# Attention and feed-forward over 64 turns in one pipeline: the second feed-forward product taken on the un-normalised residual, the value products in groups of two, and a new table of places

## The chip, the cores and the metric

The kernel runs on one core of one Trainium2 chip. The core has a matrix engine (TensorE, PE in the profile, with its weight loads listed as PEld), VectorE (DVE), ScalarE (ACT), GpSimd (POOL) and SyncE (SP), which here only issues DMAs. The metric is the device time of one execution in microseconds, the lower the better.

## The reference

Two blocks follow each other, with different attention weights and the same feed-forward weights. The input is 32 sequences of 256 tokens with 128 channels; attention has 16 heads of 8 channels.

```python
def _layernorm(x, axis=-1, eps=1e-05):
    m = jnp.mean(x, axis=axis, keepdims=True)
    v = jnp.var(x, axis=axis, keepdims=True)
    return (x - m) / jnp.sqrt(v + eps)
...
x = L0_attn_a_x
x = x + attn_a(_layernorm(x))    # rope, biases
x = x + ffn(_layernorm(x))       # one 128x128 matrix W + up_aux @ lora_up @ lora_down @ down_aux, and b
x = x + attn_b(_layernorm(x))    # scaled weights, no rope
x = x + ffn(_layernorm(x))
```

(The four calls are written short here; each attention is softmax(q k / sqrt(8)) v per head, then an output matrix.)

## The kernel before, in words

A **turn** is one sequence in one block: turns 0 to 31 are the first block, 32 to 63 the second, which reads what the first wrote to DRAM (`mid`). A **step** `c` runs from -5 to 67, and in a step every engine works on several turns at different stages: `n.has(off)` asks whether turn `c + off` exists. So in step `c` the scores that ScalarE exponentiates belong to turn `c`, those of which VectorE takes maxima to turn `c + 2`, the q and k products to turn `c + 4`, the output product `y` to turn `c - 2`. Each step has 16 places `h`, one for each head. No scheduler is at work: every engine has its own program, in the order of the loops over `c` and `h`, and tables of numbers (`PE_AT`, `ACT_AT`, `DVE_AT`, `QUADS_AT`, `QK_OUT_AT`, `POOL_ORDER`, `SP_ORDER`) say at which place a job stands. Engines meet through semaphores alone (`reach` is a wait for a count).

At each place PE issues, in this order: the key-major scores of a head (`ps_st`, L644, two products; below st(h)), a small product if one stands there, the token-major scores of a head (`ps_mx`, L655, two products; below mx(h)), and a group of value products (`ps_pv`, L668) if one stands there. ScalarE exponentiates each st(h) (L445), VectorE takes the row maxima of each mx(h) (L543). `ps_mx` has two banks, so mx(h) waits until VectorE has reduced mx(h - 2); `ps_st` has three.

The maxima go on: VectorE splits them in two bf16 parts (`mxp`), PE turns them over (`mrow`, L693), ScalarE evicts them (L456, it signals `mrow_ok`), and SP writes them as two more rows of the stacked queries `qs` (job `rows`). q and k take a longer way: product, eviction, rope in the first block, a split in three bf16 parts on GpSimd (`splits`), a store to DRAM (`parts`), and a load that stacks them into `qs` and `ks` (job `stacks`, L325 and L329, four DMAs). mx(0) of a step waits for the stacks that were issued in the step before.

SP's jobs stand in a fixed order, `parts`, `rows`, `sums`, `stacks`, `reciprocals`, and SP waits in that order: `stacks` is not issued before `rows` of the same step, and `rows` waits for `mrow_ok`.

The small products share two PSUM banks in turn: each waits until the reader of the product two before it is done (`SMALL` and `small_bank_free`). The order of the seven follows `PE_AT`.

The value products are fp32 with 32 columns each; four of them, in four column groups of the array, make one quad (`times_v(n, off, u, s)`, eight quads in a step, each at a place of its own). The `mrow` product has 32 output rows.

The second norm and the feed-forward product: `x1` (residual after attention) gets its statistics (`st2`, `var2`), GpSimd computes `rstd2`, VectorE computes `x1n` = (x1 - mean) * rstd2 (L563, two tiles), PE transposes it (L707), ScalarE evicts it, PE multiplies it by `wfT` (`z`, L729), and VectorE adds `x1b` = x1 + bias (`x2`, L612).

## Time and profile before

| | |
|---|---|
| median of 3 runs | 1198.41 us (1193.16 to 1204.79) |
| the profiled execution | 1188.72 us, its span 1186.9 us |
| mean granted TensorE clock | 0.981 |
| busy: PE, PEld, DVE, ACT, POOL | 92%, 53%, 86%, 70%, 54% |
| DMA | 148.55 MB, mean 125 GB/s |

The span runs from the first to the last instruction of the profiled execution, and all rows below count from its start. Busy shares are averages over the whole span. A PE busy time includes the modelled ends of pipelined products.

### The profile page before, as it was taken

What the parts mean: (1) busy time and instruction counts of PE and PEld (TensorE: products, weight loads), DVE (VectorE), ACT (ScalarE), POOL (GpSimd) and SP (SyncE); (2) the same over time, 40 slices, a digit from 0 to 9 for tenths busy, and PEclk for the clock granted to TensorE, in tenths of its full rate; (3) what the DMA queues carried; (4) which work ended last, traced back from release to release, by engine and by line L of the source; (5) the groups of instructions that cost most, each with busy time, mean ns of one, the idle gap of its engine ahead of it and who ended that gap; (6) DMA issues with size and microseconds to landing.
All of it is one profiled execution on the core that took longest, in us unless ns stands there. A gap on an engine that the chain in (4) does not pass through costs nothing.

```text
span 1186.9 us, 30549 instructions
## 1 busy us (share of the span) xinstructions
PE 1093.3 (92%) x9866; PEld 625.7 (53%) x9866; DVE 1018.6 (86%) x2248; ACT 833.4 (70%) x1729; POOL 640.3 (54%) x654
## 2 busy tenths in 40 slices
PE   2699999999999999999999999999999999999894
PEld 1255555555555555555555555555555555555453
DVE  2777898898999999989999999999999999998642
ACT  2266777777787777777777777777777777777571
POOL 6456767767776776776434533443453344344222
PEclk9998999999999999999999999999999999999886
DMA  3434444454454445444444444444454444444311
GB/s 115 123 100 121 137 133 127 134 138 120 129 146 132 128 130 142 124 131 138 139 131 137 139 126 126 133 139 128 129 140 122 128 135 136 129 131 136 96 37 39
DMA packets 141696, 148.55 MB, mean 125 GB/s; under 512 B 23474, under 2 KB 123954, under 8 KB 132274
## 3 DMA queue, kind: packets, MB, share of 16 engines
q1 hardware_dynamic: 141626, 147.65, 43.9%
q8 instruction: 40, 0.66, 0.2%
q14 instruction: 30, 0.25, 0.1%
HBM read 110.92 MB, written 34.60 MB: 123 GB/s over the span
## 4 chain that ended last, share of the span: by engine, by line
PE 47%; DVE 20%; DMA 13%; issue 8%; SPq 7%; POOL 2%; ACT 2%; DVEq 1%; ACTq 0%; POOLq 0%
PE ps_mx L655 12%; PE ps_st L644 11%; PE ps_pv L668 11%; DMA ks<-parts_dram 11%; DVE mx L543 10%; DVE x1n L563 6%; PE ps_small L700 4%; PE ps_small L715 3%; DVE xn L580 3%; SPq L329 2%; PE ps_small L729 1%; SPq L314 1%; PE ps_small L721 1%; SPq L325 1%; PE ps_small L686 1%
## 5 line engine op out<-in xcount | busy, mean ns | idle before, releaser
L543 DVE TENSOR_REDUCE mx<-ps_mx 128x2 f32<-128x512 f32 x1024 | 689.1, 684 | 113.9 <-PE ps_mx L655 104.0
L445 ACT ACTIVATE pt<-ps_st 128x512 f32<-128x512 f32 x1024 | 591.6, 598 | 268.8 <-PE ps_st L644 260.2
L655 PE MATMUL ps_mx<-ks,qs 72*128 72x256 bf16 x2048 | 405.3, 280 | 50.6 <-DMA ks<-parts_dram 27.8
L644 PE MATMUL ps_st<-qs,ks 74*128 74x256 bf16 x2048 | 399.8, 277 | 0.1
L668 PE MATMUL ps_pv<-pt,vpad 128*32 128x256 f32 x4096 | 330.4, 395 | 0.2
L644 PEld LDWEIGHTS ps_st<-qs,ks 74*128 74x128 bf16 x2048 | 158.4, 98 | 229.4 <-ACT pt L445 162.7
L655 PEld LDWEIGHTS ps_mx<-ks,qs 72*128 72x128 bf16 x2048 | 182.8, 99 | 135.8 <-DVE mx L543 75.3
L361 POOL TENSOR_TENSOR rstd<-ve,half_neg 128x2 f32<-128x2 f32 x64 | 44.9, 701 | 295.0 <-DVE ve L523 294.9
L668 PEld LDWEIGHTS ps_pv<-pt,vpad 128*32 128x32 f32 x4096 | 81.2, 108 | 109.2 <-issue 100.8
L563 DVE TENSOR_SCALAR x1n<-x,mv,rstd 128x128 f32<-128x128 f32 x128 | 122.2, 958 | 4.1 <-POOL rstd L361 4.1
L376 POOL TENSOR_TENSOR rstd<-ve,half_neg 128x2 f32<-128x2 f32 x64 | 44.3, 692 | 120.2 <-DVE ve L523 114.8
L369 POOL TENSOR_TENSOR part<-qk,part 128x512 bf16<-128x512 f32 x64 | 74.0, 1157 | 48.9 <-ACT part L430 46.3
L381 POOL TENSOR_TENSOR ctxn<-o_sb,rb 128x512 f32<-128x512 f32 x64 | 81.7, 1276 | 9.4 <-DMA rb<-rsum_dram 9.4
L580 DVE TENSOR_SCALAR xn<-xa,mv,rstd 128x128 f32<-128x128 f32 x128 | 74.5, 584 | 11.0 <-POOL rstd L376 11.0
L372 POOL TENSOR_TENSOR part<-rest,part 128x512 bf16<-128x512 f32 x64 | 74.0, 1157 | 5.0
L370 POOL TENSOR_TENSOR rest<-qk,part 128x512 f32<-128x512 f32 x64 | 74.0, 1157 | 0.0
L400 POOL TENSOR_TENSOR qk_cos<-qk_raw,pack_second 128x512 f32<-128x512 f32 x32 | 42.1, 1314 | 58.3 <-ACT qk_swap L435 58.3
L715 PE MATMUL ps_small<-pack_second,ctxn 128*128 128x128 f32 x512 | 69.3, 279 | 4.1 <-POOL ctxn L381 4.1
L715 PEld LDWEIGHTS ps_small<-pack_second,ctxn 128*128 128x128 f32 x512 | 63.6, 195 | 5.6 <-issue 3.7
L435 ACT ACTIVATE qk_swap<-ps_small,pack_first 64x256 f32<-64x256 f32 x128 | 53.1, 463 | 1.5
L394 POOL TENSOR_TENSOR x1b<-x,pack_rows 128x256 f32<-128x256 f32 x64 | 46.6, 728 | 0.0
L389 POOL TENSOR_TENSOR xb<-xr,pack_rows 128x256 f32<-128x256 f32 x64 | 46.5, 726 | 0.0
(58 smaller groups left out, 1002.5 us busy)
## 6 DMA issues: line engine op xcount, KB each, us to landing
qs<-parts_dram SPq DMA_DIRECT2D x64, 576.0 KB
ks<-parts_dram SPq DMA_DIRECT2D x192, 192.0 KB
parts_dram<-part SPq DMA_DIRECT2D x64, 384.0 KB, 4.8
rb<-rsum_dram SPq DMA_DIRECT2D x128, 128.0 KB
xa<-in_x SPq DMA_DIRECT2D x16, 256.0 KB, 2.8
xr<-in_x SPq DMA_DIRECT2D x16, 256.0 KB, 2.9
mid<-x SPq DMA_DIRECT2D x16, 256.0 KB, 2.3
xa<-mid SPq DMA_DIRECT2D x16, 256.0 KB, 3.0
```

Of the source, the lines that this page charges most:

```text
L369: nc.gpsimd.tensor_tensor(part[:, :, 1], now, part[:, :, 0], ALU.subtract)
L370: nc.gpsimd.tensor_tensor(rest[:, :, :], now, part[:, :, 0], ALU.subtract).then_inc(rest_ok, 1)
L372: nc.gpsimd.tensor_tensor(part[:, :, 2], rest[:, :, :], part[:, :, 1], ALU.subtract).then_inc(parts_ok, 1)
L381: nc.gpsimd.tensor_tensor(ctxn[:, :, :], o_sb[:, n.ring(-2, 2)], rb[:, :, :], ALU.mult).then_inc(norm_ok, 1)
L445: nc.scalar.activation(pt[:, u, h % 4], ps_st[:, ST_BANK[h]], ACT.Exp, scale=float(D) ** -0.5).then_inc(exp_ok, 1)
L543: nc.vector.tensor_reduce(mx[:, n.ring(2, 2), :, h], ps_mx[:, h % 2], AX, ALU.max, negate=True).then_inc(mx_ok, 1)
L563: last = nc.vector.tensor_scalar(x1n[:, i], x1[:, i], mv2[:, i, 0:1], rstd2[:, i:i + 1], ALU.subtract, ALU.mult)
L580: last = nc.vector.tensor_scalar(xn[:, i], xa_now[:, i], mv1[:, i, 0:1], rstd1[:, i:i + 1], ALU.subtract, ALU.mult)
L644: last = mm(ps_st[:, ST_BANK[h], s], ks[0:KALL, r, h, s * 128:s * 128 + 128], qs[0:KALL, r, h, :], start=True, stop=True)
L655: last = mm(ps_mx[:, h % 2, i], qs[0:KMAX, r, h, i * 128:i * 128 + 128], ks[0:KMAX, r, h, :], start=True, stop=True)
L668: last = mm(ps_pv[32 * j:32 * j + 32, r], vpad[:, n.ring(off, 2), s, i, r * 4 + j, :], pt[:, u, j, s], start=(i == 0 and s == 0), stop=(i ...
L715: last = mm(bank[:, i * C:i * C + C], ctxn[:, r, i * 128:i * 128 + 128], woP[a][r], start=(r == 0), stop=(r == 1))
```

## The change

1. `x1n` and its transpose are gone. PE transposes `x1` itself (`x1T`), multiplies it by a `wfT` from which, once at the start, the mean over its input channels was subtracted, and VectorE finishes with `z * rstd2 + x1b` in two instructions, one for each tile. All of this belongs to turn `c - 3` in step `c` now; the last part was in step `c + 1` before.
2. The value products are issued as four groups of two quads, at places 6, 10, 14 and 18 (18 is place 2 of the next step).
3. `mxp` is padded with zeros to 128 columns, so that the `mrow` product has 128 output rows.
4. The places of the small products and of their evictions are new, and with them the order in which the two PSUM banks go round. On VectorE the first norm `xn` stands at places 9 and 10 (7 and 8 before), on GpSimd `x1b` comes before `norm`.
5. The setup has one product and one subtraction more for `wfT`, and two memsets on GpSimd.

```diff
-PE_AT = {"z": 0, "xnT": 1, "mrow": 3, "q": 5, "k": 5, "x1nT": 9, "y0": 12, "y1": 12, "v": 13}
-ACT_AT = {"xnT": 3, "o_sb": 3, "mrow": 3, "x1nT": 9, "v": 13}
-DVE_AT = {"var2": 2, "mxp1": 0, "mxp2": 1, "x2": 1, "st1_0": 2, "st1_1": 3, "var1": 4, "x1n_0": 5, "x1n_1": 6,
-          "xn_0": 7, "xn_1": 8, "recip": 10, "x1": 12, "st2_0": 14, "st2_1": 15}
-
-QK_OUT_AT = [{(0, 0): 5, (1, 0): 6, (0, 1): 7, (1, 1): 7, (0, 2): 9, (1, 2): 9},
-             {(0, 0): 6, (1, 0): 7, (0, 1): 8, (1, 1): 9}]
-
-QUADS_AT = {(0, 0): 6, (0, 1): 7, (1, 0): 9, (1, 1): 10, (2, 0): 14, (2, 1): 17, (3, 0): 18, (3, 1): 19}
-POOL_ORDER = ["splits", "rstd2", "rstd1", "norm", "x1b", "xb", "rope"]
+PE_AT = {"xnT": 0, "x1T": 1, "mrow": 3, "z": 4, "q": 5, "k": 7, "y0": 9, "y1": 11, "v": 13}
+ACT_AT = {"xnT": 1, "x1T": 2, "o_sb": 3, "mrow": 4, "v": 14}
+DVE_AT = {"mxp1": 0, "mxp2": 1, "var2": 2, "st1_0": 3, "st1_1": 4, "var1": 5, "x2_0": 7, "x2_1": 8, "recip": 11,
+          "xn_0": 9, "xn_1": 10, "x1": 12, "st2_0": 13, "st2_1": 14}
+
+QK_OUT_AT = [{(0, 0): 6, (0, 1): 7, (0, 2): 7, (1, 0): 8, (1, 1): 9, (1, 2): 10},
+             {(0, 0): 6, (0, 1): 7, (1, 0): 8, (1, 1): 9}]
+
+QUADS_AT = {0: 6, 1: 10, 2: 14, 3: 18}
+POOL_ORDER = ["splits", "rstd2", "rstd1", "x1b", "norm", "xb", "rope"]
...
-        mxp = sb("mxp", [128, TT, 2, H], BF16)
+        mxp = sb("mxp", [128, TT, 128], BF16)
...
-        SMALL = {"z": (-4, x2_ok), "xnT": (4, xnT_ok), "mrow": (1, mrow_ok), "qk": (4, qk_ok),
-                 "x1nT": (-3, x1nT_ok), "y": (-2, x1_ok), "v": (1, v_ok)}
+        SMALL = {"z": (-3, x2_ok), "xnT": (4, xnT_ok), "mrow": (1, mrow_ok), "qk": (4, qk_ok),
+                 "x1T": (-3, x1T_ok), "y": (-2, x1_ok), "v": (1, v_ok)}
...
                 if job == "rstd2" and n.has(-3):
 
                     reach(pool, ve2_ok, n, 1, -2)
+                    reach(pool, x2_ok, n, 1, -3)
                     nc.gpsimd.tensor_tensor(rstd2[:, :], ve2[:, :], half_neg[:, :], ALU.pow).then_inc(rstd2_ok, 1)
...
-                    reach(pool, x2_ok, n, 1, -3)
+                    reach(pool, x1_ok, n, 1, -2)
...
-                    if h == ACT_AT["x1nT"] and n.has(-3):
-                        reach(act, x1nT_ps, n, 1, -2)
+                    if h == ACT_AT["x1T"] and n.has(-3):
+                        reach(act, x1T_ps, n, 1, -2)
                         reach(act, z_ps, n, 1, -3)
-                        nc.scalar.activation(x1nT[:, :], small(n, "x1nT")[:, 0:T], ACT.Copy).then_inc(x1nT_ok, 1)
+                        nc.scalar.activation(x1T[:, :], small(n, "x1T")[:, 0:T], ACT.Copy).then_inc(x1T_ok, 1)
...
+                nc.vector.tensor_tensor(wfT, wfT, ps_pv[:, 1, 0:128], ALU.subtract).then_inc(setup_dve, 1)
...
-                        if h == DVE_AT[f"x1n_{i}"] and n.has(-3):
-
-                            if i == 0:
-                                reach(dve, rstd2_ok, n, 1, -2)
-                                reach(dve, x1nT_ps, n, 1, -3)
-                            last = nc.vector.tensor_scalar(x1n[:, i], x1[:, i], mv2[:, i, 0:1], rstd2[:, i:i + 1],
-                                                           ALU.subtract, ALU.mult)
-                            if i == 1:
-                                last.then_inc(x1n_ok, 1)
...
-                    if h == DVE_AT["x2"] and n.has(-4):
-
-                        reach(dve, x1b_ok, n, 1, -3)
-                        reach(dve, z_ps, n, 1, -3)
-                        if n.c % 2 == 0:
-                            reach(dve, x2_out, n, 8, -6)
-                        nc.vector.tensor_tensor(x2[:, (n.c - 4) // 2 % 2, n.c % 2], tiles(small(n, "z")),
-                                                x1b[:, :, :], ALU.add).then_inc(x2_ok, 1)
+                    for i in range(TT):
+                        if h == DVE_AT[f"x2_{i}"] and n.has(-3):
+
+                            if i == 0:
+                                reach(dve, rstd2_ok, n, 1, -2)
+                                reach(dve, x1b_ok, n, 1, -2)
+                                reach(dve, z_ps, n, 1, -2)
+                                if n.c % 2:
+                                    reach(dve, x2_out, n, 8, -5)
+                            last = nc.vector.scalar_tensor_tensor(
+                                x2[:, (n.c - 3) // 2 % 2, (n.c - 3) % 2, i], tiles(small(n, "z"))[:, i],
+                                rstd2[:, i:i + 1], x1b[:, i], ALU.mult, ALU.add)
+                            if i == 1:
+                                last.then_inc(x2_ok, 1)
...
-            def times_v(n, off, u, s):
+            def times_v(n, off, u):
 
                 i, r = u % 2, u // 2
-                if s == 0:
-                    reach(pe, exp_ok, n, 16, off, 4 * u + 4)
-                    if u == 0:
-                        reach(pe, v_ok, n, 1, off + 1)
-                        reach(pe, o_ok, n, 1, off)
-                for j in range(4):
-                    last = mm(ps_pv[32 * j:32 * j + 32, r], vpad[:, n.ring(off, 2), s, i, r * 4 + j, :],
-                              pt[:, u, j, s], start=(i == 0 and s == 0), stop=(i == 1 and s == 1))
-                if s == 1:
-                    last.then_inc(pv_ps, 1)
+                reach(pe, exp_ok, n, 16, off, 4 * u + 4)
+                if u == 0:
+                    reach(pe, v_ok, n, 1, off + 1)
+                    reach(pe, o_ok, n, 1, off)
+                for s in range(TT):
+                    for j in range(4):
+                        last = mm(ps_pv[32 * j:32 * j + 32, r], vpad[:, n.ring(off, 2), s, i, r * 4 + j, :],
+                                  pt[:, u, j, s], start=(i == 0 and s == 0), stop=(i == 1 and s == 1))
+                last.then_inc(pv_ps, 1)
...
-                        last = mm(bank[0:2 * H, i * 128:i * 128 + 128], mxp[:, i].rearrange("p a h -> p (a h)"),
-                                  ident_bf[:, :], start=True, stop=True)
+                        last = mm(bank[:, i * 128:i * 128 + 128], mxp[:, i], ident_bf[:, :], start=True, stop=True)
...
-                if name == "x1nT":
+                if name == "x1T":
 
                     if 0 in pieces:
-                        reach(pe, x1n_ok, n, 1, -2)
+                        reach(pe, x1_ok, n, 1, -2)
                     for i in pieces:
-                        last = nc.tensor.transpose(bank[:, i * 128:i * 128 + 128], x1n[:, i], ident)
-                    done = x1nT_ps
+                        last = nc.tensor.transpose(bank[:, i * 128:i * 128 + 128], x1[:, i], ident)
+                    done = x1T_ps
...
-                        reach(pe, x1nT_ok, n, 1, -3)
+                        reach(pe, x1T_ok, n, 1, -2)
                     for i in pieces:
-                        last = mm(bank[:, i * C:i * C + C], x1nT[:, i * 128:i * 128 + 128], wfT,
+                        last = mm(bank[:, i * C:i * C + C], x1T[:, i * 128:i * 128 + 128], wfT,
...
```

In the order fences the line numbers are each kernel's own, `x3` counts like instructions in a row, and the brackets name the semaphores waited for.

ScalarE, before, from place 0 to place 4 of a step (`pt<-ps_st` is the exponential of a head, `mrow` and `o_sb` are evictions):

```order
L445 ACTIVATE pt<-ps_st 128x512 [waits pv_ps,st_ps]
L445 ACTIVATE pt<-ps_st 128x512 [waits st_ps] x3
L450 ACTIVATE xnT<-ps_small 128x256 [waits v_ps,xnT_ps]
L456 ACTIVATE mrow<-ps_small 32x256 [waits mrows_in,mrow_ps]
L461 ACTIVATE o_sb<-ps_pv 128x512 [waits norm_ok,pv_ps]
L445 ACTIVATE pt<-ps_st 128x512 [waits pv_ps,st_ps]
```

ScalarE in the changed kernel, the exponentials of places 1 to 4 and what stands between them:

```order
L448 ACTIVATE pt<-ps_st 128x512 [waits st_ps]
L453 ACTIVATE xnT<-ps_small 128x256 [waits v_ps,xnT_ps]
L448 ACTIVATE pt<-ps_st 128x512 [waits st_ps]
L482 ACTIVATE x1T<-ps_small 128x256 [waits z_ps,x1T_ps]
L448 ACTIVATE pt<-ps_st 128x512 [waits st_ps]
L464 ACTIVATE o_sb<-ps_pv 128x512 [waits norm_ok,pv_ps]
L448 ACTIVATE pt<-ps_st 128x512 [waits pv_ps,st_ps]
L459 ACTIVATE mrow<-ps_small 32x256 [waits mrows_in,mrow_ps]
```

`mrow` stood behind the fourth exponential and `xnT`; it now stands behind the fifth, with `o_sb` and that exponential ahead of it.

PE, before, places 11 to 13 (the output product `y` is L715, in one piece):

```order
L644 MATMUL ps_st<-qs,ks 128x256 [waits exp_ok]
L644 MATMUL ps_st<-qs,ks 128x256
L715 MATMUL ps_small<-pack_second,ctxn 128x128 [waits norm_ok,qk_ok]
L715 MATMUL ps_small<-pack_second,ctxn 128x128 x3
L655 MATMUL ps_mx<-ks,qs 128x256 [waits mx_ok]
L655 MATMUL ps_mx<-ks,qs 128x256
L644 MATMUL ps_st<-qs,ks 128x256 [waits exp_ok]
L644 MATMUL ps_st<-qs,ks 128x256
L721 MATMUL ps_small<-pack_second,xnT 128x128 [waits x1nT_ok]
L721 MATMUL ps_small<-pack_second,xnT 128x128
```

PE in the changed kernel, places 8 and 9 (the first half of `y` is L716):

```order
L79 REGISTER_ALU
L658 MATMUL ps_mx<-ks,qs 128x256 [waits mx_ok]
L658 MATMUL ps_mx<-ks,qs 128x256
L647 MATMUL ps_st<-qs,ks 128x256 [waits exp_ok]
L647 MATMUL ps_st<-qs,ks 128x256
L716 MATMUL ps_small<-pack_second,ctxn 128x128 [waits norm_ok,x2_ok]
L716 MATMUL ps_small<-pack_second,ctxn 128x128
L79 REGISTER_ALU
L658 MATMUL ps_mx<-ks,qs 128x256 [waits mx_ok]
L658 MATMUL ps_mx<-ks,qs 128x256
```

`y` moved from place 12 to places 9 and 11; its bank was freed by `qk_ok` and is now freed by `x2_ok`, and the token-major scores of place 9 stand behind it.

VectorE, before, places 5 to 10:

```order
L543 TENSOR_REDUCE mx<-ps_mx 128x2
L563 TENSOR_SCALAR x1n<-x,mv,rstd 128x128
L543 TENSOR_REDUCE mx<-ps_mx 128x2
L563 TENSOR_SCALAR x1n<-x,mv,rstd 128x128
L543 TENSOR_REDUCE mx<-ps_mx 128x2
L580 TENSOR_SCALAR xn<-xa,mv,rstd 128x128
L543 TENSOR_REDUCE mx<-ps_mx 128x2
L580 TENSOR_SCALAR xn<-xa,mv,rstd 128x128
L543 TENSOR_REDUCE mx<-ps_mx 128x2 x2
L588 RECIPROCAL rinv<-rs 128x32
```

VectorE in the changed kernel, places 6 to 11 (L612 is the new `x2`):

```order
L548 TENSOR_REDUCE mx<-ps_mx 128x2 x2
L612 SCALAR_TENSOR_TENSOR x<-ps_small,rstd,x1b 128x128
L548 TENSOR_REDUCE mx<-ps_mx 128x2
L612 SCALAR_TENSOR_TENSOR x<-ps_small,rstd,x1b 128x128
L548 TENSOR_REDUCE mx<-ps_mx 128x2
L576 TENSOR_SCALAR xn<-xa,mv,rstd 128x128
L548 TENSOR_REDUCE mx<-ps_mx 128x2
L576 TENSOR_SCALAR xn<-xa,mv,rstd 128x128
L548 TENSOR_REDUCE mx<-ps_mx 128x2
L584 RECIPROCAL rinv<-rs 128x32
```

The two `x1n` are gone, and the two `x2` that give `x2_ok` stand behind the maxima of places 7 and 8.

## Rows read from the trace of the kernel before

**Rows 1.** The windows view, steady stretch: busy us by engine, granted clock, DMA share.

```profile
...
800.00:900.00 100.00, 96.44 (x898) 55.70 (x894) 92.64 (x205) 73.44 (x150) 42.23 (x46) 1.00 0.46 131
...
```

**Rows 2.** The page's chain that ended last, shares of the span by line.

```profile
...
PE ps_mx L655 12%; PE ps_st L644 11%; PE ps_pv L668 11%; DMA ks<-parts_dram 11%; DVE mx L543 10%; DVE x1n L563 6%; PE ps_small L700 4%; PE ps_small L715 3%; DVE xn L580 3%; SPq L329 2%; PE ps_small L729 1%; SPq L314 1%; PE ps_small L721 1%; SPq L325 1%; PE ps_small L686 1%
...
```

**Rows 3.** The chain in order of time, two steps: start, length, what.

```profile
...
426.01 0.39 PE ps_mx L655 x2
...
429.98 0.26 ACT mrow L456
...
436.14 7.14 DMA ks<-parts_dram
...
443.40 0.39 PE ps_mx L655 x2
...
460.78 0.40 PE ps_mx L655 x2
...
```

**Rows 4.** PE's timeline late in the steady stretch: start us, us, instruction.

```profile
...
1082.69 0.38 PE L655 MATMUL ps_mx<-ks,qs 72*128 72x256 bf16 x2
...
```

**Rows 5.** What SP's queue waited for: total us, times, longest.

```profile
...
SPq L88 <- ACT mrow L456: 121.3, 61, 6.5
...
```

**Rows 6.** PE's timeline in a step of the second half.

```profile
...
803.69 0.38 PE L655 MATMUL ps_mx<-ks,qs 72*128 72x256 bf16 x2
804.00 0.64 PE L668 MATMUL ps_pv<-pt,vpad 128*32 128x256 f32 x8
804.58 0.39 PE L644 MATMUL ps_st<-qs,ks 74*128 74x256 bf16 x2
804.80 0.38 PE L655 MATMUL ps_mx<-ks,qs 72*128 72x256 bf16 x2
...
808.35 0.39 PE L644 MATMUL ps_st<-qs,ks 74*128 74x256 bf16 x2
808.67 0.28 PE L693 MATMUL ps_small<-ident_bf,mxp 128*32 128x128 bf16 x2
808.89 0.39 PE L655 MATMUL ps_mx<-ks,qs 72*128 72x256 bf16 x2
...
```

**Rows 7.** PE's timeline in the drain at the end.

```profile
...
1161.31 1.50 PE L668 MATMUL ps_pv<-pt,vpad 128*32 128x256 f32 x24
...
```

**Rows 8.** What PE waited for: total us, times, longest.

```profile
...
PE ps_small L707 <- DVE x1n L563: 18.9, 54, 2.8
...
```

**Rows 9.** ScalarE's timeline around the eviction of mrow, same step.

```profile
...
808.78 0.60 ACT L445 ACTIVATE pt<-ps_st 128x512 f32<-128x512 f32 x1 [0.52 <-PE ps_st L644]
809.27 0.38 ACT L450 ACTIVATE xnT<-ps_small 128x256 f32<-128x256 f32 x1
809.54 0.36 ACT L456 ACTIVATE mrow<-ps_small 32x256 bf16<-32x256 f32 x1
810.00 0.60 ACT L461 ACTIVATE o_sb<-ps_pv 128x512 f32<-128x512 f32 x1
...
```

**Rows 10.** Groups of instructions: shapes, count, busy us, mean ns, idle before.

```profile
...
L543 DVE TENSOR_REDUCE mx<-ps_mx 128x2 f32<-128x512 f32 x1024 | 689.1, 684 | 113.9 <-PE ps_mx L655 104.0
...
L563 DVE TENSOR_SCALAR x1n<-x,mv,rstd 128x128 f32<-128x128 f32 x128 | 122.2, 958 | 4.1 <-POOL rstd L361 4.1
...
L394 POOL TENSOR_TENSOR x1b<-x,pack_rows 128x256 f32<-128x256 f32 x64 | 46.6, 728 | 0.0
...
L509 DVE SCALAR_TENSOR_TENSOR pack_rows<-ps_pv,pack_rows 128x128 f32<-128x128 f32 x1 | 0.3, 341 | 0.0
...
```

**Rows 11.** The windows view, two stretches near the start.

```profile
...
94.50:98.30 3.80, 1.93 (x20) 1.19 (x20) 1.94 (x3) 1.32 (x3) 3.72 (x4) 1.00 0.14 43
98.40:105.10 6.70, 6.70 (x35) 3.00 (x34) 3.95 (x10) 3.42 (x7) 1.95 (x3) 0.50 0.45 135
...
```

**Rows 12.** VectorE's timeline at the very end.

```profile
...
1180.04 0.99 DVE L563 TENSOR_SCALAR x1n<-x,mv,rstd 128x128 f32<-128x128 f32 x2 [0.81 <-POOL rstd L361]
1183.70 0.42 DVE L612 TENSOR_TENSOR x<-ps_small,x1b 128x256 f32<-128x256 f32 x1 [2.68 <-PE ps_small L729]
```

36 lines of the change are left out of this document (20 added, 16 removed).

## The prediction, made before the changed kernel ran

> **What bounds the kernel now.** I read the busy times of a steady stretch first, then the chain that ended last, then the timelines of single steps. In the steady stretch PE is busy 96.4% and VectorE 92.6%, at a granted clock of 1.00 [rows 1]. So these two engines, which hand the token-major scores mx(h) back and forth over two banks, look like the bound. The chain says something else as well: 11% of the span is the landing of the stacked keys, `ks<-parts_dram` [rows 2], and at 7.14 us each [rows 3] that is about 18 of the 61 steps in which stacks are issued. In those steps the time runs round a loop that passes PE only for a quarter of its length. From mx(0) at 426.01 PE goes through places 0 to 3 to the `mrow` product, ScalarE evicts it (ends at 430.24, which is 4.23 us after mx(0)), SP, which had been waiting for it, issues `rows`, `sums` and `stacks`, the stacks land at 443.28, and mx(0) of the next step starts at 443.40: 17.39 us, and the next turn of the loop takes 17.38 [rows 3]. I call this loop A, and the one of PE and VectorE loop B. The mean step is 17.28 us: mx(0) at 426.01 and, 38 steps on, at 1082.69 [rows 3, 4]. Two loops of nearly one length therefore stand side by side, and the shorter one is hidden. That SP stood still for `mrow` in 61 steps, 121.3 us in all, two in each [rows 5], says that nothing else on SP's queue starts loop A's second part: the eviction of `mrow` does.
>
> "Trainium Kernel Development and Optimization" in the Trainium skill (Performance Expectations) says that the busy time of matmuls is a bad measure of how near a kernel is to its roof, and points to the weight loads; these are busy 55.7% in the same row. By PE's 96.4% all that is saved on PE would come off the time, by the page's rule that share promises nothing. The chain bears the page out in the steps of loop A.
>
> **PE's own work, part by part.** A group of value products costs a change of the array's shape on both sides. Between two pairs of scores PE needs 0.22 us (804.58 to 804.80), ahead of a group 0.31 (803.69 to 804.00), and the group keeps PE 0.58 until the next pair starts [rows 6]: 0.67 with its way in. How two quads in a row run is shown only in the drain, where three took 1.50 against 0.64 for one [rows 6, 7], so 0.43 for each added one. A double group is 1.10 instead of 1.34, and four of them save 0.96 in a step. `mrow` has the same change: 0.32 ahead of it and 0.22 for itself [rows 6]; with 128 output rows I take the pair's 0.22 ahead and half of that for half the columns, which saves 0.21 (bounds 0 and 0.21). Together 1.17.
>
> **VectorE.** Two `x1n` go, 122.2 us over 64 steps or 1.91 in each [rows 10]; the old `x2` of 0.42 [rows 12] becomes two instructions that read PSUM with a per-row factor, for which the row of the same form in the setup says 0.341 [rows 10]. The balance is -1.65. PE's own wait for `x1n`, 18.9 us or 0.30 a step, goes [rows 8].
>
> **What loop B gets in place of it.** Two new waits, both through the two shared banks. First, the q product (place 5) now comes two behind `mrow`, so it waits for `mrow_ok`. PE: mx(0), st(1), `x1T`, mx(1), st(2), mx(2) at 0.22 each, 0.05 of waiting for VectorE's maximum of mx(0) (0.43 and 0.684 [rows 10]), and 1.10 for the double group bring st(3) to 2.47 after mx(0); PE is ready for q at about 4.1 (five pairs of 0.22 or halves of it, and 0.44 for z, an estimate from twice a pair). `mrow_ok` comes at 4.7 (below), so PE waits 0.6. Queued behind it are mx(5) and all that follows. Second, the first half of `y` (place 9) waits for `x2_ok`, and mx(9) stands behind it. mx(7) starts at about 4.7 + 0.43 + 0.22 + 0.44 + 1.10 + 0.22 + 0.43 = 7.5 (q and k at 0.43, an estimate from the added quad). Its maximum starts 0.43 later, as an exponential does behind its scores (808.35 to 808.78) [rows 6, 9]; then come two maxima of 0.684 and two `x2` of 0.341 [rows 10], so `x2_ok` is at 10.0. PE has done mx(7), st(8), mx(8) and st(9) by 8.4. It waits 1.6, and VectorE, which has nothing to do until mx(9) is through, waits after that. Loop B after is then 17.28 - 1.17 - 0.30 + 0.6 + 1.6 = 18.0 if only the named wait goes, or 16.7 if all of VectorE's 1.65 comes off instead of 0.30; I take 17.3, in between, as VectorE at 92.6% was waited for in more places than that one. So in place of a gain of some 1.5 us a step, loop B stays about where it was.
>
> **What loop A gets.** Before, the eviction of `mrow` stood behind the exponential of place 3 and `xnT`. Now it stands behind the exponentials of places 3 and 4 and `o_sb`. In the new order: st(3) at 2.47, its exponential 0.43 later, then 0.49 to the next instruction (808.78 to 809.27), 0.49 for `o_sb`, which has the same shape and the same 0.60, 0.49 for the exponential of place 4, and 0.36 for `mrow` itself [rows 9]: 2.47 + 0.43 + 3 x 0.49 + 0.36 = 4.73 against 4.23. The double group ahead of st(3) brings it forward, but the two instructions ahead of `mrow` cost more, and 0.50 is left. `xnT` (0.27 until `mrow` starts) has moved out of the way and is counted. From there on nothing in the loop changes: the same DMAs with the same bytes in the same order on the same queue. `o_sb` ends before `mrow` now, so `sums` does not wait longer. `rinv` comes one place later, but its write and what follows stand behind the stacks on SP. The transfer is the only cover: nothing of the 0.50 is hidden where it is the landing that mx(0) waits for.
>
> How much of it counts depends on how far A was behind B in the other 43 steps. No view gives that for each step. It is between 0 and 0.7; I take 0.2 on the mean, near the rows in which A leads. A after: 17.28 - 0.2 + 0.50 = 17.6 (17.1 to 17.8). That is longer than 17.3 for B, so the step goes from 17.28 to 17.6, +0.3 (bounds -0.2 and +0.6, where B at 18.0 is cut by what overlaps). Over 60 steps: **+18 us** (-12 to +36).
>
> **The ends.** At the very end `x1n` at 1180.04 begins a way over the transpose, the eviction and z to `x2` at 1183.70 [rows 12]: 3.66. In the new order transpose, eviction and z run beside the statistics, and behind `rstd2` stands `x1b` at 0.73 and one more `x2` of 0.34 [rows 10]: -2.6. The setup gets a product and a subtraction, at most 0.9 by the setup's instruction of 0.341 [rows 10] and its neighbours; the first stacks are under way meanwhile, so I take 0.5. The memsets, `x1b` ahead of `norm` and the padding of `mxp` I cost at nothing: the `rb` transfer is waited for by `norm` anyway, and GpSimd is busy 42.2% [rows 1]; without that cover `x1b` would cost its 0.73 ahead of `y`, where PE waits 1.6 already. Sum: 18 - 2.6 + 0.5 = +16. The profiled execution's 1188.7 becomes 1205. It lies 9.7 below the median of the runs, and the sum is taken over to it: 1198.4 + 16 = **1214**.
>
> **Rivals.** *Loop A does not lead.* If the landing comes sooner when it is asked for later, B alone sets the step. At its lower end of 16.7 that is -0.6 x 60 - 2 = -38: 1160 by the median. It decides if the part from `mrow_ok` to mx(0), 13.2 us in the first step of rows 3, falls below 12.5. Against it: the same bytes go over the same queue. At its most, with no new wait for `y` and q, it would be -1.47 a step, 1108; I give that nothing of its own. Chance of this side 0.15.
>
> *Nothing measurable.* A has more slack than I take, 0.4, and B is 17.2: +0.1 a step, 1203. For it: 43 of 61 steps are not on the chain with their landing. Chance 0.25.
>
> *The clock falls.* Early in the run PE was busy 1.93 of 3.80 us, at 1.00 (2.4 GHz), while it waited for stacks; then the granted clock stood at 0.50 (1.2 GHz) for 6.7 us, with PE busy all of them [rows 11]. Half speed for 6.7 us takes 3.4 us of PE's work, of which a step that waits 2 us hides some. Now every step holds waits of 1.6 and 0.6. If one step in five falls, 12 x 3 = +36 on top: 1250. Against it: no wait in the steady stretch is as long as that one, and the clock is 1.00 there. Chance 0.08.
>
> "TensorE: Matmul & The Clock Gate" in the Trainium skill (A second HAM failure mode: psum-queue depth-cycling) tells of such a case: short idle times of PE between groups of matmuls let its clock swing between the two levels. In the steady stretch here the clock holds, so no run yet shows that for short waits.
>
> **How the numbers follow.** My forecast has 0.52: 1214, its own range 1204 to 1230. About 1%, 12 us, is what a measurement of this kernel can tell from no change. 0.07 of the forecast's chance lies below that bound, with the 0.25 it makes 0.32 for within 1%; slower has 0.45 + 0.08 = 0.53, faster 0.15. The range goes from 1182, which takes in the weaker half of the first rival, to 1238; left out are the rest of that rival and most of the falling clock, some 0.15.
>
> **What would show it.** Right: steps of some 17.6 us; the eviction of `mrow` ending 4.7 after mx(0); the landing of `ks` on the chain with more than 11%; a wait of PE at the first half of `y`, released by VectorE's `x2`, above 1 us in each step; PE busy below 90%; groups of two quads at 1.07 in PE's timeline. Wrong: mx(0) not waiting for stacks, and steps below 17.2. The forecast fails if the part after `mrow_ok` shrinks as `mrow_ok` comes later.

## The result, and the profile after

The changed kernel took 1219.86 us (median of 4 runs, 1219.13 to 1229.13) against 1195.79 (1192.70 to 1204.79) for the kernel before on the same chip: a ratio of 1.0207, 95% interval 1.0130 to 1.0283. It is slower by more than 1%, and the time lies in the forecast's own range of 1204 to 1230, 6 us above the 1214 named. The profiled execution has a span of 1217.2 us, 30.3 more than before.

Where the 30.3 lie is read from the first and the last mx(0) in PE's timelines: +2.0 up to the mx(0) of step 0 (62.71 before, 64.67 after), +38.6 over the 61 steps from there to the last mx(0) (1117.13 and 1157.67), and -10.3 behind it (69.80 and 59.50). So the steps lost more than the whole, and the end gave a quarter of that back.

First the answers to the views that the prediction began with. The steady stretch in the windows view, against [rows 1]:

```profile
...
800.00:900.00 100.00, 89.64 (x853) 58.34 (x851) 79.91 (x191) 68.11 (x145) 40.03 (x44) 0.97 0.43 125
...
```

PE is busy 89.6% instead of 96.4, VectorE 79.9% instead of 92.6, and the program is slower: relief of these two engines did not make the steps shorter. The granted clock, the third number from the end, is 0.97; it was 1.00.

The chain by line on the page, against [rows 2], and two steps of it in order of time, against [rows 3]:

```profile
...
PE ps_pv L671 14%; DMA ks<-parts_dram 11%; PE ps_mx L658 11%; PE ps_st L647 10%; DVE mx L548 6%; PE ps_small L701 4%; PE ps_small L716 4%; ACT pt L448 2%; DVE x L612 2%; SPq L330 2%; DVE xn L576 2%; ACT mrow L459 1%; SPq L326 1%; SPq L315 1%; PE ps_small L722 1%
...
```

```profile
...
407.39 0.33 PE ps_mx L658 x2
...
411.92 0.37 ACT mrow L459
...
418.25 7.02 DMA ks<-parts_dram
...
425.39 0.39 PE ps_mx L658 x2
...
442.86 0.39 PE ps_mx L658 x2
...
```

The landing of `ks` takes 7.02 us where it took 7.14, and still has 11% of the chain. From mx(0) at 407.39 to the end of the `mrow` eviction at 412.29 it is 4.90 here, it was 4.23. The step is 18.00, the next 17.47. `DVE x`, which is `x2`, is new on the chain. The mean step follows from PE's timeline, mx(0) of step 6 and of step 59 (53 steps):

```profile
...
172.14 0.39 PE L658 MATMUL ps_mx<-ks,qs 72*128 72x256 bf16 x2
...
1123.20 0.27 PE L658 MATMUL ps_mx<-ks,qs 72*128 72x256 bf16 x1
...
```

951.06 / 53 = 17.94, against 17.28 in the same steps before. The mean hides two kinds of step: 12 of the 53 take 18.82, the other 41 take 17.69. One of the 12 begins with mx(0) at 691.28. PE, ScalarE and VectorE in it, from their timelines:

```profile
...
692.52 0.39 PE L658 MATMUL ps_mx<-ks,qs 72*128 72x256 bf16 x2
692.85 1.07 PE L671 MATMUL ps_pv<-pt,vpad 128*32 128x256 f32 x16
693.85 0.39 PE L647 MATMUL ps_st<-qs,ks 74*128 74x256 bf16 x2
694.08 0.28 PE L695 MATMUL ps_small<-ident_bf,mxp 128*128 128x128 bf16 x2
694.19 0.38 PE L658 MATMUL ps_mx<-ks,qs 72*128 72x256 bf16 x2
...
696.14 0.70 PE L701 MATMUL ps_small<-xnT,pack_second 128*128 128x256 f32 x2 [0.46 <-ACT mrow L459]
...
701.38 0.71 PE L716 MATMUL ps_small<-pack_second,ctxn 128*128 128x128 f32 x4 [1.24 <-DVE x L612]
...
```

```profile
...
694.77 0.59 ACT L464 ACTIVATE o_sb<-ps_pv 128x512 f32<-128x512 f32 x1
695.25 0.60 ACT L448 ACTIVATE pt<-ps_st 128x512 f32<-128x512 f32 x1
695.72 0.36 ACT L459 ACTIVATE mrow<-ps_small 32x256 bf16<-32x256 f32 x1
...
```

```profile
...
700.98 0.34 DVE L612 SCALAR_TENSOR_TENSOR x<-ps_small,rstd,x1b 128x128 f32<-128x128 f32 x1
...
```

The row of a double group is 1.07; it begins 0.33 after mx(2), and st(3) begins 1.00 after it. `mrow` ends at 696.08, 4.80 after mx(0). PE waits 0.46 for it at q, and 1.24 at the first half of y for `x2`, which ends at 701.32, 10.04 after mx(0). Then comes what makes this step one of the 12. The same step in the windows view:

```profile
...
694.00:697.40 3.40, 2.94 (x24) 2.19 (x22) 2.18 (x7) 2.37 (x6) 0.70 (x1) 1.00 0.29 90
697.50:702.60 5.10, 3.86 (x38) 2.56 (x38) 3.33 (x10) 3.71 (x9) 3.28 (x4) 1.00 0.63 183
702.65:706.06 3.41, 3.41 (x25) 1.92 (x25) 2.47 (x4) 1.12 (x3) 3.22 (x3) 0.50 0.57 149
706.10:710.10 4.00, 3.95 (x42) 2.70 (x41) 3.68 (x9) 2.65 (x6) 0.17 (x1) 1.00 0.25 72
...
```

1.3 us after the wait of y ends, the granted clock goes to 0.50 (1.2 GHz) for 3.41 us in which PE has no idle time, and then back to 1.00 (2.4 GHz). All 12 falls of the 53 steps begin 10.4 to 11.7 us after mx(0), behind that wait. Before, not one of these steps had a fall. What PE and SP waited for in all:

```profile
...
PE ps_small L716 <- DVE x L612: 73.8, 59, 1.3
...
PE ps_small L701 <- ACT mrow L459: 19.6, 44, 0.6
PE ps_mx L658 <- DMA ks<-parts_dram: 19.5, 18, 8.1
...
```

```profile
...
SPq L88 <- ACT mrow L459: 121.6, 50, 4.4
...
```

The wait at y is there in 59 steps, 1.25 in each. The `x1n` wait of [rows 8] is gone. SP stood as long for `mrow` as in [rows 5].

### The profile page after: what moved, and what is told of

It reads as the page before. It is cut to its first block, busy times and chain, and to the rows that moved or that the text cites. A ratio compares the mean times of both kernels' runs of the same rounds, so it can differ in the third digit from the quotient of the medians.

```text
span 1217.2 us, 30580 instructions
## 1 busy us (share of the span) xinstructions
PE 1050.1 (86%) x9868; PEld 673.8 (55%) x9868; DVE 934.1 (77%) x2185; ACT 819.7 (67%) x1729; POOL 638.0 (52%) x656
## 4 chain that ended last, share of the span: by engine, by line
PE 46%; DMA 13%; issue 12%; DVE 12%; SPq 6%; ACT 6%; POOL 5%; DVEq 1%; ACTq 0%; POOLq 0%
PE ps_pv L671 14%; DMA ks<-parts_dram 11%; PE ps_mx L658 11%; PE ps_st L647 10%; DVE mx L548 6%; PE ps_small L701 4%; PE ps_small L716 4%; ACT pt L448 2%; DVE x L612 2%; SPq L330 2%; DVE xn L576 2%; ACT mrow L459 1%; SPq L326 1%; SPq L315 1%; PE ps_small L722 1%
## 5 line engine op out<-in xcount | busy, mean ns | idle before, releaser
L548 DVE TENSOR_REDUCE mx<-ps_mx 128x2 f32<-128x512 f32 x1024 | 697.0, 683 | 228.8 <-PE ps_mx L658 220.3
L658 PE MATMUL ps_mx<-ks,qs 72*128 72x256 bf16 x2048 | 404.9, 280 | 31.4 <-DMA ks<-parts_dram 19.5
L671 PE MATMUL ps_pv<-pt,vpad 128*32 128x256 f32 x4096 | 283.6, 396 | 0.7 <-ACT pt L448 0.5
L647 PEld LDWEIGHTS ps_st<-qs,ks 74*128 74x128 bf16 x2048 | 177.2, 98 | 137.6 <-issue 100.9
L671 PEld LDWEIGHTS ps_pv<-pt,vpad 128*32 128x32 f32 x4096 | 109.0, 111 | 101.6 <-issue 48.6
L716 PE MATMUL ps_small<-pack_second,ctxn 128*128 128x128 f32 x512 | 90.7, 304 | 80.7 <-DVE x L612 73.8
L716 PEld LDWEIGHTS ps_small<-pack_second,ctxn 128*128 128x128 f32 x512 | 73.3, 207 | 99.4 <-DVE x L612 74.4
L436 ACT ACTIVATE qk_raw<-ps_small,pack_first 128x256 f32<-128x256 f32 x64 | 30.1, 471 | 61.6 <-PE ps_small L701 61.5
L433 ACT ACTIVATE qk<-ps_small,pack_first,pack_rows 128x256 f32<-128x256 f32 x64 | 36.7, 573 | 45.1 <-PE ps_small L701 45.1
L438 ACT ACTIVATE qk_swap<-ps_small,pack_first 64x256 f32<-64x256 f32 x128 | 60.0, 469 | 2.7
L701 PE MATMUL ps_small<-xnT,pack_second 128*128 128x256 f32 x128 | 41.5, 405 | 14.3 <-ACT mrow L459 14.3
```

The source lines that it names most:

```text
L548: nc.vector.tensor_reduce(mx[:, n.ring(2, 2), :, h], ps_mx[:, h % 2], AX, ALU.max, negate=True).then_inc(mx_ok, 1)
L647: last = mm(ps_st[:, ST_BANK[h], s], ks[0:KALL, r, h, s * 128:s * 128 + 128], qs[0:KALL, r, h, :], start=True, stop=True)
L658: last = mm(ps_mx[:, h % 2, i], qs[0:KMAX, r, h, i * 128:i * 128 + 128], ks[0:KMAX, r, h, :], start=True, stop=True)
L671: last = mm(ps_pv[32 * j:32 * j + 32, r], vpad[:, n.ring(off, 2), s, i, r * 4 + j, :], pt[:, u, j, s], start=(i == 0 and s == 0), stop=(i ...
L701: last = mm(bank[:, w * T:(w + 1) * T], (wqT, wkT)[w][a], xnT[:, n.ring(4, 4)], start=True, stop=True)
L716: last = mm(bank[:, i * C:i * C + C], ctxn[:, r, i * 128:i * 128 + 128], woP[a][r], start=(r == 0), stop=(r == 1))
```

## The experiments

All twelve in one table. The mean step is that of steps 6 to 58 from mx(0) to mx(0); beside it that of the steps that no fall of the clock touches, the number of steps in which a fall begins, the end of the `mrow` eviction after mx(0), and how long the stacks had landed when mx(0) began (0.05 to 0.12 is a mx(0) that waited for them). Each is a mean from that run's timelines. In runs 3 and 5 another six and two steps hold the rest of a fall that began in the step before; in run 8 no step is free of falls. Runs 1 to 4, 5 to 8, 9 to 11 and 12 ran on four different chips, each with the kernel before beside it, so that between those groups only ratios and steps can be compared.

| kernel | ratio to before, interval | step | no fall | falls | mrow | ready |
|---|---|---|---|---|---|---|
| before | 1 | 17.28 | 17.28 | 0 | 4.21 | 0.29 |
| after | 1.0207 (1.0130-1.0283) | 17.94 | 17.69 | 12 | 4.80 | 0.46 |
| 1 mrow first | 0.9956 (0.9902-1.0009) | 17.45 | 17.15 | 10 | 3.87 | 0.36 |
| 2 x2 early | 1.0289 (1.0194-1.0383) | 17.97 | 17.73 | 13 | 5.10 | 0.10 |
| 3 both | 1.0123 (1.0044-1.0202) | 17.70 | 17.22 | 12 | 4.26 | 0.11 |
| 4 filler at y | 1.0178 (1.0089-1.0267) | 17.73 | 17.73 | 0 | 4.82 | 0.21 |
| 5 before, mrow late | 1.0821 (1.0731-1.0911) | 19.00 | 18.45 | 12 | 6.19 | 0.12 |
| 6 before, groups | 0.9916 (0.9882-0.9949) | 17.20 | 17.08 | 4 | 4.14 | 0.28 |
| 7 = 1 + 4 | 0.9929 (0.9895-0.9964) | 17.18 | 17.18 | 0 | 3.83 | 0.22 |
| 8 stacks first | 1.2630 (1.2550-1.2711) | 22.55 | - | 41 | 6.06 | 4.77 |
| 9 = 7, moves late | 1.0164 (1.0082-1.0246) | 17.63 | 17.58 | 4 | 4.01 | 0.29 |
| 10 before, moves late | 1.0212 (1.0132-1.0291) | 17.57 | 17.36 | 4 | 4.33 | 0.56 |
| 11 = 6, moves late | 1.0140 (1.0059-1.0222) | 17.62 | 17.41 | 9 | 4.26 | 0.34 |
| 12 = 3 + filler at mx(0) | 0.9783 (0.9737-0.9829) | 17.17 | 17.17 | 0 | 3.85 | 0.10 |

**1. The eviction of `mrow` put back ahead.**

```diff
-ACT_AT = {"xnT": 1, "x1T": 2, "o_sb": 3, "mrow": 4, "v": 14}
+ACT_AT = {"xnT": 1, "x1T": 2, "o_sb": 4, "mrow": 3, "v": 14}
```

Expected: 

> The changed kernel with the eviction of `mrow` one place earlier on ScalarE, ahead of `o_sb` (places 3 and 4 swapped). Theory A (the loop from mx(0) over `mrow_ok` and the landing of the stacks sets most steps, and its second part has a fixed length): `mrow_ok` comes at 3.75 instead of 4.74 after mx(0), the stacks are issued 0.5 to 1.0 earlier, the wait of q goes, the step without a clock fall goes from 17.69 to 17.0-17.2, the falls behind the wait of y stay; 1180 to 1195 in all. Rival B (PE and VectorE with the wait of y set the step): the stacks land earlier and stand ready for longer, only the wait of q goes, and since y's wait hangs on VectorE the step stays within 0.15 of 17.9: 1210 to 1220.

Measured 1195.30 us (1181.56 to 1200.63). Two places exchanged in one table take the loss away: `mrow` 0.93 earlier, steps without a fall 0.54 shorter, at 17.15 as theory A had it. The falls stayed, 10 of them. Not all of the 0.93 reached the stacks: the first of them is issued 3.58 after the eviction instead of 3.19, and SP waits for `parts` ahead of them in 17 steps instead of 4. From mx(0) to the landing loop A takes 16.95 instead of 17.43 in the steps without a fall, 0.48 less. Rival B is out: with PE's wait of y left in place the step followed the eviction. The edit also takes away q's wait (no row of PE waiting for `mrow` is left), so not all of the 0.54 is loop A's.

**2. The wait of y taken away.** Both `x2` one and two places earlier, and `x1b`, which they need, ahead of `rstd1`.

```diff
-DVE_AT = {"mxp1": 0, "mxp2": 1, "var2": 2, "st1_0": 3, "st1_1": 4, "var1": 5, "x2_0": 7, "x2_1": 8, "recip": 11,
+DVE_AT = {"mxp1": 0, "mxp2": 1, "var2": 2, "st1_0": 3, "st1_1": 4, "var1": 5, "x2_0": 6, "x2_1": 6, "recip": 11,
-POOL_ORDER = ["splits", "rstd2", "rstd1", "x1b", "norm", "xb", "rope"]
+POOL_ORDER = ["splits", "rstd2", "x1b", "rstd1", "norm", "xb", "rope"]
```

Expected: 

> The changed kernel with both `x2` at place 6 of VectorE (were 7 and 8) and `x1b` ahead of `rstd1` on GpSimd, so that `x2_ok` is there before PE comes to the first half of y; `mrow_ok` stays where it is. Theory A: the wait of y (1.2 us in each step) goes and with it the twelve falls of the clock that come 1.2 us behind it (about 14 us); the length of the loop over the stacks stays 17.5, so steps are 17.5 to 17.6, with mx(0) waiting for the stacks in nearly all: 1195 to 1203. Rival B: all of the wait comes off every step, 17.9 to 16.7: 1150 to 1160. Rival C (the falls do not come from that wait): the falls stay, 1208 to 1216.

Measured 1224.59 us (1223.18 to 1231.99): no gain at all, and every theory missed. Rival B is out by 65 us: the 1.25 that PE no longer waits for `x2` in a step did not come off (y still waits, 0.34 in 52 steps, for GpSimd's `ctxn`). It became a wait at mx(0): PE's rows for the stacks go from 19.5 us in 18 waits to 82.8 in 62, and the stacks are awaited in nearly all steps. That half is loop A as forecast. But the falls did not go, they moved to the new wait. PE at the start of one step, and the windows around it:

```profile
...
748.12 0.39 PE L658 MATMUL ps_mx<-ks,qs 72*128 72x256 bf16 x2 [2.83 <-DMA ks<-parts_dram]
...
```

```profile
...
744.00:748.00 4.00, 1.29 (x16) 0.75 (x8) 1.52 (x4) 1.15 (x3) 0.10 (x1) 1.00 0.27 80
748.90:752.30 3.40, 3.40 (x25) 1.48 (x23) 2.23 (x8) 1.61 (x4) 0.96 (x2) 0.50 0.48 139
...
```

Here the slow 3.4 us lie between mx(0) and the `mrow` product, on loop A itself, and the eviction of this step ends 6.23 after mx(0) instead of 4.74. The next stacks are late by that, and PE waits again. Even and odd steps tell the two loops apart. Of the steps without a fall the odd ones went from 17.90 to 18.00 and the even ones from 17.50 to 17.29. In the changed kernel mx(0) had waited for its stacks behind 15 of the 19 odd ones and behind 9 of the 22 even ones: there loop A set the odd steps, and y's wait counted in a part of the even ones.

**3. Both edits.**

Expected: 

> Both edits together: `mrow` evicted one place earlier, both `x2` at place 6, `x1b` ahead of `rstd1`. Theory A: the loop over the stacks is 16.5 to 17.0 and the loop of PE and VectorE below that, no falls; step 16.6 to 17.1, 1140 to 1165, faster than both kernels; the gain is larger than the sum of the two edits alone if the two loops hide each other. Rival B: no more than the y edit alone brings.

Measured 1208.44 us (1205.11 to 1211.24): slower than edit 1 alone (1195.30 on the same chip). Theory A's 1140 to 1165 fell. The loop of PE and VectorE is well below the other (mx(0) waits for stacks in nearly every step). Six of the 12 falls begin in PE's wait at the end of a step and last 6.83 us, so that they slow the start of the next one. PE at the start of such a step, and the window of the fall around it:

```profile
...
393.05 0.61 PE L658 MATMUL ps_mx<-ks,qs 72*128 72x256 bf16 x2 [2.77 <-DMA ks<-parts_dram]
...
```

```profile
...
392.80:399.50 6.70, 6.45 (x39) 3.98 (x40) 3.99 (x10) 2.71 (x7) 3.91 (x5) 0.50 0.31 97
...
```

The `mrow` eviction of this step ends 6.04 after mx(0), 3.82 in the steps without a fall. The 18 steps that a fall touches take 18.65 on the mean, the other 35 take 17.22. What the edit saved on PE came back as idle time ahead of mx(0), and that as a slow start of the loop that leads. Run 12 tests that.

**4. Work put into the wait of y.** Only PE's program gets longer; the extra products write a bank of scores that the next st overwrites.

```diff
+                if name == "y" and 0 in pieces and n.has(0):
+                    reach(pe, exp_ok, n, 16, 0, ST_BEFORE[10] + 1)
+                    for i in range(6):
+                        mm(ps_st[:, ST_BANK[10], 0], ident_bf[:, :], mxp[:, :, :].rearrange("p a h -> p (a h)"),
+                           start=True, stop=True)
```

Expected: 

> The changed kernel with six products of 128x256 in bf16 put on PE ahead of the first half of y, where it waits for `x2_ok`; they write a bank of the scores that is overwritten next, and nothing reads them. PE has more to do and nothing waits less. If the clock falls because of that wait: no falls at 0.50 in the steady stretch, the steps that were 18.8 come down to 17.5-17.8, and the time falls by 10 to 15 us to 1204-1210 although work was added. If the falls have another cause: twelve falls as before, and 1219 to 1235, the more the less the wait covers the added 0.7 us.

Measured 1214.31 us (1209.90 to 1217.26). PE's timeline in a step, and a stretch of the windows view whose granted clock was 0.97 in the changed kernel:

```profile
...
701.23 0.83 PE L684 MATMUL ps_st<-mxp,ident_bf 128*128 128x256 bf16 x6 [0.27 <-ACT pt L448]
702.21 0.71 PE L721 MATMUL ps_small<-pack_second,ctxn 128*128 128x128 f32 x4
...
```

```profile
...
850.00:900.00 50.00, 46.61 (x458) 30.16 (x459) 40.28 (x96) 34.79 (x75) 19.88 (x22) 1.00 0.45 126
...
```

There is no fall left in the 53 steps, and their mean is 17.73, what the steps without a fall took before the edit (17.69). Work was added and the falls went, so they came from the wait. The mean granted clock of all four executions says the same, 0.976 to 0.993 against 0.967 to 0.978 in the changed kernel. The gain over the 53 steps is 11 us, but the first steps gave 4.7 back (a fall of 10 us early in the run) and the end 1.2. What is left for the whole, 5.5 us at the medians where 10 to 15 were expected, is not clear of the noise: the intervals of the two ratios (1.0178 and 1.0207) overlap.

**5. The kernel before with a late eviction.** `"mrow": 3` becomes `"mrow": 4` in its `ACT_AT`, nothing else.

Expected: 

> The kernel before with one edit: the eviction of `mrow` one place later on ScalarE, behind `o_sb` and the exponential of place 4. PE and VectorE have the same work in the same order, and no product waits for that eviction before place 9. Theory A (the loop over the stacks leads, with a slack of 0.2 to 0.3): `mrow_ok` goes from 4.21 to about 5.2 after mx(0), the step from 17.28 to 17.9-18.0, 1235 to 1245. Rival B (PE and VectorE set the step, the stacks only follow): the margin between landing and mx(0) shrinks and the step stays within 0.15: 1195 to 1205.

Measured 1287.02 us (1281.33 to 1297.04), 42 above the upper end of theory A. PE and ScalarE in one undisturbed step:

```profile
...
801.79 0.39 PE L655 MATMUL ps_mx<-ks,qs 72*128 72x256 bf16 x2 [0.83 <-DMA ks<-parts_dram]
...
```

```profile
...
806.11 0.60 ACT L461 ACTIVATE o_sb<-ps_pv 128x512 f32<-128x512 f32 x1 [0.35 <-PE ps_pv L668]
806.60 0.59 ACT L445 ACTIVATE pt<-ps_st 128x512 f32<-128x512 f32 x1
807.08 0.36 ACT L456 ACTIVATE mrow<-ps_small 32x256 bf16<-32x256 f32 x1
...
```

`mrow` ends 5.65 after mx(0), 1.44 later than in the kernel before (0.35 of it is `o_sb` waiting for PE's groups, which I had left out), and the steps that no fall touches are 1.17 longer. 1.44 less the 0.17 by which the stacks no longer stand ready is 1.27, which is 0.1 more than that. One place on ScalarE, an engine that is busy 73% [rows 1], is worth 8% of the time, falls included. It shows loop A most plainly: the kernel before already stood at its edge. The rest of the mean step's 1.72 are falls, as in run 2, behind the wait for the stacks; theory A had left them out and had put `mrow` at 5.2.

**6. The kernel before with the groups alone.** `times_v` and `QUADS_AT` of the change, nothing else.

Expected: 

> The kernel before with the value products in 4 groups of 16 and nothing else of the change. PE is relieved by about 1 us a step, and two of the single groups that stood ahead of `mrow` (places 1 and 3) are gone, a double one at place 2 stays, so `mrow` comes 0.3 to 0.8 earlier. Theory A: the step falls by that and by what slack there is, to 16.7-17.0, 1165 to 1185; the saving that PE has beyond it shows as a longer wait of mx(0) for stacks. Rival B (PE's own work sets the step): the whole saving comes off, 16.3, about 1140. Rival C (the longer wait for the stacks makes the clock fall): falls at 0.50 behind mx(0), and no gain or a loss, 1190 to 1215.

Measured 1181.06 us (1176.58 to 1183.42). Steps without a fall lose 0.20 of the 0.96 that PE saves; rival B is out, and four falls came (rival C in small). Theory A's sum was too hopeful by 0.1 to 0.4 in one term: I had let `mrow` come 0.3 to 0.8 earlier, and it came 0.07 earlier on the mean. PE's timeline shows the double group in the place of the single ones, right ahead of st(3) and `mrow`:

```profile
...
773.06 1.07 PE L668 MATMUL ps_pv<-pt,vpad 128*32 128x256 f32 x16
774.07 0.39 PE L644 MATMUL ps_st<-qs,ks 74*128 74x256 bf16 x2
774.39 0.28 PE L692 MATMUL ps_small<-ident_bf,mxp 128*32 128x128 bf16 x2
...
```

**7. Edits 1 and 4 together.**

Expected: 

> The changed kernel with `mrow` evicted ahead of `o_sb` and with the six idle products of 128x256 ahead of the first half of y (the first and the fourth edit together). If the falls of the clock and the loop over the stacks are two costs that stand side by side: no falls in the steady stretch, steps of 17.15 to 17.25 in all, mx(0) waiting for stacks in more of them than 17.45 had it, 1180 to 1188, faster than the kernel before. If the ten falls of the first edit are hidden by the stacks: no gain over its 1195, 1193 to 1200.

Measured 1182.91 us (1178.55 to 1188.75). No fall, steps of 17.18: the two costs stand side by side and both can be taken away. Its ratio is not clearly below that of run 1 (0.9956); what tells them apart is the number of falls (10 and none) and the step (17.45 and 17.18). It is no faster than run 6, which has no change of the FFN and none of the order.

**8. The stacks ahead of `sums` on SP.**

```diff
-SP_ORDER = ["parts", "rows", "sums", "stacks", "reciprocals"]
+SP_ORDER = ["parts", "rows", "stacks", "sums", "reciprocals"]
```

Expected: 

> The changed kernel with the stacks issued on SP ahead of `sums` (and of the store of x2): 2 to 3 issues of 0.5 to 1.2 us go out of the loop over the stacks behind `rows`, up to the landing of the parts, which has been 1.4 ahead on the mean. `mrow_ok` and PE's program are unchanged. Theory A: the stacks land about 1.2 earlier, the steps in which they were awaited (margin 0.12, 17.6 to 18.1) come down to those in which they were not (17.45), the falls behind the wait of y stay: step 17.6 to 17.7, 1200 to 1208. Rival B (the landing does not lead): within 3 of 1220. Rival C (`sums` three us later makes `rinv` and `norm` late, and y waits for it): 1225 to 1240.

Measured 1503.46 us (1501.47 to 1506.19): slower, as rival C had it, but far worse than I priced it and by another way, since y waits for `ctxn` in 4 steps only (8.0 us). What VectorE waited for:

```profile
...
DVE rinv L584 <- DMA rs<-o_sb: 155.6, 63, 5.4
...
```

In the changed kernel that wait was 7.3 us in 3 waits. The two small `rs` transfers of 8 KB now stand behind the 1.15 MB of the stacks on the one queue and land 2.5 us too late for `rinv`, VectorE stands in front of mx(12) and what follows, and a fall begins in 41 of 53 steps. The stacks landed early, 4.8 us before PE came to them. So the run says nothing on loop A.

**9, 10, 11. The loads of x and the store of x2 behind the stacks.** They stood between `rows` and the stacks; `rows`, `sums` and the stacks keep their order.

```diff
-SP_ORDER = ["parts", "rows", "sums", "stacks", "reciprocals"]
+SP_ORDER = ["parts", "rows", "sums", "stacks", "moves", "reciprocals"]
```

Expected of run 7 with it: 

> The changed kernel with `mrow` evicted ahead of `o_sb`, the six idle products ahead of y, and the loads of x and the store of x2 issued on SP behind the stacks (they stood between `rows` and the stacks; from `rows` to the first stack it was 2.9 in even steps and 3.6 in odd ones). If the loop over the stacks still leads: 0.7 less in odd steps where the parts have landed by then (0.65 on the mean over all steps), 0.1 to 0.3 a step on the mean, 17.18 to 16.9-17.05, 1165 to 1177. If the landing of the parts has taken over as the last wait: no gain, 1180 to 1187, the stacks' issue following the parts at once (0.02).

Of the kernel before with it: 

> The kernel before with one edit: loads of x and store of x2 issued on SP behind the stacks. PE, VectorE, ScalarE and GpSimd keep their programs. Theory A (the loop over the stacks leads in the odd steps, 17.12 of 17.31 there, 16.86 in the even): odd steps lose up to 0.4, then PE and VectorE lead at about 17.1: 17.28 to 17.05-17.15, 1183 to 1190. Rival B (PE and VectorE set all steps): no change, 1192 to 1198.

Of run 6 with it: 

> The kernel before with the value products in 4 groups of 16 and with the loads and the store behind the stacks. With the groups alone the step was 17.20 (17.08 without a fall), the loop over the stacks 16.68 in even and 17.16 in odd steps. Theory A: odd steps lose 0.3 to 0.6, the mean goes to 16.8-17.0, 1165 to 1174; more than the sum of the two edits alone, since each takes the cover off the other. If the parts' landing takes over, no more than the groups alone: 1178 to 1184.

Measured 1206.96, 1212.49 and 1203.64 us: each slower than the kernel that it was made from, by 22 to 24 us (runs 6 and 7 ran on another chip). None of my expectations had that. SP's own waits in the kernel before, then in run 10:

```profile
...
SPq L338 <- DMA rsum_dram<-rinv: 236.3, 64, 6.7
...
SPq L325 <- DMA parts_dram<-part: 8.4, 8, 2.4
...
```

```profile
...
SPq L340 <- DMA rsum_dram<-rinv: 284.2, 64, 6.9
...
SPq L327 <- DMA parts_dram<-part: 42.3, 45, 2.8
...
```

The 256 KB moves left one place in the queue and took another, ahead of the small write of `rinv`. From issue to landing that write takes 4.8 us at the median instead of 4.0, SP stands 0.75 longer for it in each step (48 / 64) and issues `rb` later, and `parts`, the next on the queue, lands later too: the stacks now wait for `parts` in 45 steps instead of 8, and follow its landing at once. The last wait of the loop had changed hands. That the odd steps' loop became shorter (16.68 against 17.12 in the kernel before) shows that the edit did what it was for; the even ones, which come behind the two blocks moved in an odd step, paid more (17.31 against 16.86). In run 10 four falls, all behind a wait for the stacks, make 0.21 of the 0.29 by which the mean step grew; in runs 9 and 11 the steps without a fall grew by 0.40 and 0.33 themselves.

**12. Run 3 with work put into the wait for the stacks.**

```diff
+                    reach(pe, mx_ok, n, 16, 2, h - 1)
+                    for i in range(8):
+                        mm(ps_mx[:, 0, 0], ident_bf[:, :], mxp[:, :, :].rearrange("p a h -> p (a h)"),
+                           start=True, stop=True)
                     reach(pe, stacks_in, n, STACKS, 3)
```

Expected: 

> The third edit (`mrow` first, both `x2` at place 6, `x1b` ahead of `rstd1`), where mx(0) waits for the stacks in nearly every step (121.8 us in 76 waits of PE and its weight loads) and twelve steps hold a fall of the clock, most of them right behind that wait, ahead of the `mrow` product. Added: eight idle products of 128x256 in bf16 ahead of mx(0), about 0.9 us, into a bank that mx(0) overwrites. If the falls behind mx(0) are what made that kernel slower than the first edit alone: hardly any falls, `mrow_ok` back from 4.26 to 3.8 after mx(0), the step from 17.70 to 17.2-17.45, 1182 to 1196. If they are only a symptom (the stacks come late for another reason, and PE would wait anyway): falls gone, but the step stays at 17.6-17.7, 1202 to 1210. If the added products delay mx(0) in steps where the stacks are there in time: slower than 1210.

Measured 1173.39 us (1169.98 to 1175.11), below the 1182 to 1196 expected. PE at the start of a step, and the steady stretch:

```profile
...
759.76 1.04 PE L656 MATMUL ps_mx<-mxp,ident_bf 128*128 128x256 bf16 x8
761.29 0.39 PE L662 MATMUL ps_mx<-ks,qs 72*128 72x256 bf16 x2 [0.49 <-DMA ks<-parts_dram]
...
```

```profile
...
800.00:900.00 100.00, 96.61 (x969) 65.80 (x968) 85.61 (x203) 73.02 (x156) 44.03 (x49) 1.00 0.49 136
...
```

No falls; `mrow` back from 4.26 to 3.85; the step from 17.70 to 17.17. The "symptom" rival is out: run 3 was slow because of the falls ahead of `mrow`. The steps that no fall touched were already as short there, 16.92 in the even and 17.44 in the odd ones against 16.89 and 17.46 here, so the falls make all of the 0.53. It is the fastest of all, 2.2% below the kernel before and, by the two ratios, 4.2% below the changed kernel. The stacks are awaited in 46 of the 53 steps, so loop A leads in nearly all of them.

## Why the prediction was right, and where its terms were off

**What bounds the kernel: right.** Two loops of nearly one length, and what the change took from PE and VectorE worth little. Runs 5, 1 and 6 show loop A from three sides: lengthen it by 1.44 and the step grows by 1.17, shorten it by 0.48 and the step loses 0.54 (q's wait went with it), relieve PE alone and 0.2 of 0.96 comes off. In the changed kernel it sets the odd steps; in the even ones y's wait counts as well (run 2).

**PE's own terms: right.** A double group costs PE 1.11 with its way in (0.33 ahead of it and 1.00 to st(3), less a pair's 0.22) against 1.10 forecast; `mrow` begins 0.23 after st(3) and mx(3) 0.11 behind it, 0.34 against 0.33. VectorE's 1.65 is real too (92.6% of 17.28 is 16.0 us a step, 79.9% of 17.94 is 14.3), and the step did not get shorter with it. The FFN edit was not run by itself; runs 6 and 7 bound it.

**The new waits: right in place, 0.14 and 0.35 too long.** q waits 0.46 (forecast 0.6), since PE came to it at 4.40 and not 4.1. y waits 1.25 (forecast 1.6): `x2_ok` came at 10.04 as forecast (10.0), PE at 8.86 and not 8.4.

**Loop A's +0.50: right, the slack taken off it too large.** 4.80 against 4.21, +0.59 on the mean, and 4.74 in most of the undisturbed steps (4.73 forecast). The transfer kept its length (9.49 from the first stack's issue to the landing, 9.56 before), and all that follows the eviction takes 12.63 in the steps without a fall, 12.78 before, so the loop grew by 0.44. The sum took off a slack of 0.2; the stacks stand ready for 0.25 in those steps and did for 0.29 before, so hardly any of it was used up. With 0.50 - 0.2 the step was to be 17.6; the 41 steps without a fall are 17.69, +0.41.

**The term that was mis-sized: "+0.3" for the step, mainly because the clock was kept out of it.** The rival *the clock falls* came true along with the forecast, not instead of it. I had set them against each other and given the rival 0.08, with the argument that no wait of the steady stretch was as long as the 1.9 us of idle time at [rows 11]. A wait of 1.25 was enough. It fell in 12 of 53 steps, near the "one in five" of that paragraph, but a fall costs 1.13 (18.82 - 17.69) and not 3: it lasts 3.41 us at half speed, which is 1.7 of PE's work, so some 0.6 of that was hidden in the step. No other of the 61 steps has a fall, so they cost 12 x 1.13 = 13.6 us of the 38.6; the 25.0 that are left are 0.41 in each of 61 steps, and the forecast said 18.

The sentence of "TensorE: Matmul & The Clock Gate" in the Trainium skill (A second HAM failure mode: psum-queue depth-cycling) that was left without a verdict, that short idle times of PE swing its clock, agrees with the rows at 702.65 here, 0.50 for 3.41 us behind a wait of 1.24.

**The ends: +0.5 and -2.6 forecast, +2.0 and -10.3 measured.** From the products of the setup's biases to the second transposition of `xn` it takes 2.48 (14.47 to 16.95) instead of 1.86 (14.66 to 16.52), so the new product and subtraction cost 0.62 there, near the 0.5 of the forecast. At the mx(0) of step -1 the changed kernel is 0.64 behind (48.21 and 47.57); the rest of the 2.0 is lost in that step, and why was not tried. The end gained more for a reason that the sum did not hold. The windows view of the kernel before just behind its last mx(0), and the same place after:

```profile
...
1123.00:1136.00 13.00, 13.00 (x74) 6.68 (x73) 6.21 (x11) 5.76 (x11) 1.88 (x3) 0.50 0.17 46
...
```

```profile
...
1163.50:1176.50 13.00, 11.47 (x125) 7.40 (x118) 8.24 (x21) 7.89 (x16) 2.71 (x4) 1.00 0.21 61
...
```

Before, PE did 74 entries in 13 us at 0.50 without a pause; after, 125 at 1.00. That fall lasted 17 us, so some 8 us of the end's gain is a fall that did not come, an estimate from half speed for that long; it leaves some 2 for the 2.6 of the forecast. Why it did not come was not tried. The errors partly cancel, and that the time came within 6 us of 1214 is in part luck: the steps took 38.6 and not 18, the ends gave 8.3 and not 2.1, so that the spans differ by 30.3 where the sum said 16. The medians differ by 24.1, since the profiled execution of before was one of the shorter ones (1188.7) and that of after stands at its median.

## What to carry to other kernels

Where PE stops for a transfer that hangs on a small eviction, follow that loop around all engines before counting anybody's work: one place on an engine that is busy 73% cost 8% here, and 0.96 us of PE's work saved in a step brought 0.2. An idle time of PE had two prices here, itself and the slow clock that may follow, and the second depended on where it fell: behind y it hit a loop with some slack, behind mx(0) it hit the loop that led, and a filler of about 1 us kept the clock up in both places. Where steps with and without a fall are compared, a fall that began in the step before must be counted too. On a single queue there is no "later": what is moved behind one transfer stands ahead of another, and the next one's wait must be priced with it.

## What the hardware showed that was not expected

A wait of 1.25 us a step made the granted clock fall to 0.50 for 3.41 us in 12 of 53 steps; the same wait filled for all but some 0.3 us left it at 1.00 in all 53. Products whose results nobody reads, 0.83 us of them, took the mean step from 17.94 to 17.73 (run 4), and 1.04 us of them took it from 17.70 to 17.17 (run 12). Two transfers of 8 KB, put behind 1.15 MB on the same queue, made VectorE wait 2.5 us a step. Left open: why four waits of one length give one fall and three times none, and why the landing of the same stacks takes between 9.0 and 10.4 us from step to step in the two kernels.
